# A cross-attention layer with LoRA on eight cores: one order list for five engines, or one list for each

## The edit

`ORDER`, `WINDOWS` and `attention_order` go, and so do the loops over the loads and the queries' pieces. Each engine gets a list of words of its own; a word with a count stands for the next steps of its kind, so the order within a kind is kept and the order between kinds is set separately on each engine. The loads of SyncE, the splits of ScalarE and VectorE and TensorE's query products are now in the lists too. A step of the queries is one block of 128 columns in place of a whole piece, and a step of the keys (`k`, and `kh`, `kl` for its two splits) is one half of the heads in place of both. The operations and their waits are the same; `pe.wait_ge(const_set, 3)` moves into `turn_max`. ScalarE, VectorE and GpSimd are rewritten in the same manner as the two engines shown.

```diff
--- before.py
+++ after.py
-KVAB_AFTER = 11
-QAB_AFTER = 15
-FOLD_AFTER = (14, 15)
-WINDOWS = {
-    "xa": [(-10.41, 9.63)],
...
-ORDER = attention_order()
+def steps(order):
+
+    seen, out = {}, []
+    for word in order.split():
+        kind, _, count = word.partition("*")
+        for _ in range(int(count or 1)):
+            out.append((kind, seen.setdefault(kind, 0)))
+            seen[kind] += 1
+    return out
+
+
+
+PE_ORDER = """
+q*36 fold q*18 fold q*5 fold*2 xa q*5 fold*2 xab fold k*8 fold v*3 k v*3 k*2 v*2 k v k*9 v*2 k*7 v*7 nat*2 k*2
+nat k*2 nat*2 v*3 nat v*7 nat v nat v*2 nat v turn v nat v nat v*2 nat v nat score v nat score v nat score*2 nat
+v score nat v turn score*2 v nat*2 score v score v nat score v score nat v score nat v*2 score nat score nat den
+score*2 pv score*2 turn nat score pv score*2 nat pv score nat*2 score*2 pv score*2 nat*2 score pv score nat
+score nat pv score*2 den score turn score o*2 score*2 o*2 score o score pv score*2 o*2 score oa pv score o score
+o score pv score*2 o score o score den score o oend o*4 oend pv den o*3 pv*2 o*4 oa o*6 oend o*3 oend
+"""
+
+ACT_ORDER = """
+xh*2 wqh xh wqh*2 xh wqh*2 xh wqh*5 kvab wqh xh wqh xh wqh*3 xh wqh qab kvh wqh kvh ch kvh*2 xah ch qh ch*2 qh
+ch*2 qh*2 kvh*3 ch kvh ch*4 kh*2 ch*4 vo ch kh*2 woh neg vo oab exp*5 neg exp*7 vo woh exp*5 neg exp*7 ath exp*3
+woh exp*2 woh exp*3 neg exp*4 ath exp woh exp woh exp*2 woh*2 exp*3 toh exp*5 ath*2 toh
+"""
+
+DVE_ORDER = """
+xl0 wql*10 kvabl wql*6 kva qabl kva*2 wql kva kvl*2 xal kva kvl*2 ql kva ql*3 kva kvl*3 kva kvl kl*2 max*3 kl
+max*3 kl max*16 oabl max*2 inv*4 max*2 norm max*4 atl max*2 inv*4 norm atl wol*3 tol wol inv*4 norm atl inv*4
+norm atl tol add*5
+"""
+
+POOL_ORDER = """
+xl*7 bl cl*16 one wol sum1*4 wol sum1*4 sum2*4 wol sum1 wol sum1*3 sum2*4 sum1*4
+"""
+
+SP_ORDER = """
+x*3 wq*2 x wq*2 x wq*4 kvab wq*3 x qab x*2 wq*3 wkv c wkv*2 wq wkv*2 c*5 wkv c*3 wkv c*4 wkv c q_st*3 c k_st c
+k_st*2 q_st k_st wo oab k_st max k_st*3 wo max wo*3 max wo*2 res wo max out*5
+"""
+
+PE_STEPS = steps(PE_ORDER)
+ACT_STEPS = steps(ACT_ORDER)
+DVE_STEPS = steps(DVE_ORDER)
+POOL_STEPS = steps(POOL_ORDER)
+SP_STEPS = steps(SP_ORDER)
+O_SEQ = list(range(2 * RH)) + [2 * k + m for m in range(2) for k in range(RH, KC)]
+ADD_LIST = [(b, m, c0, c1) for b in range(NB) for m in range(2) for c0, c1 in ADDS[b][m]]
...
         def _(sp):
-            for i, (n, c0, c1) in enumerate(WQ_PIECES):
...
-            for b, (c0, c1) in enumerate(K_COLS):
-                for k in range(KC):
...
-            for kind, u, i in ORDER:
+            for kind, n in SP_STEPS:
+                if kind == "x":
+                    sp.dma_start(x_raw[:, n, :], x_t[n]).then_inc(x_in[n], 16)
+                elif kind == "wq":
+                    i = n + ACT_LOADS
+                    w, c0, c1 = WQ_PIECES[i]
+                    sp.dma_start(wq_raw[w][:, c0:c1], wq[w % HALVES, w // HALVES, :, c0:c1]).then_inc(wq_in[i], 16)
+                elif kind == "kvab":
+                    sp.dma_start(bkv_raw[:, :], bkv).then_inc(kvab_in, 16)
+                    sp.dma_start(akv_raw[:, :], akv_t).then_inc(kvab_in, 16)
+                elif kind == "qab":
+                    sp.dma_start(a_raw[:, :, :], aq).then_inc(qab_in, 16)
+                    sp.dma_start(b_raw[:, :], bq).then_inc(qab_in, 16)
+                elif kind == "wkv":
+                    sp.dma_start(wkv_raw[:, :, n, :], wkv[n]).then_inc(wkv_in[n], 16)
+                elif kind == "c":
+                    b, k = n // KC, n % KC
+                    c0, c1 = K_COLS[b]
+                    sp.dma_start(ct_raw[:, k, c0:c1], ctx_t[k, :, c0:c1]).then_inc(ctx_in[b][k], 16)
+                elif kind == "max":
+                    h, b = UNITS[n]
+                    sp.wait_ge(m_neg, n + 1)
                     sp.dma_start(qst[STK:STM, h * JH:(h + 1) * JH, :, b, :].bitcast(F32)
                                  .rearrange("p j r q -> p (j r) q"),
...
         def _(pe):
+            q_parts = [(i, n, r) for i, (n, c0, c1) in enumerate(WQ_PIECES) for r in range(c0 // P, c1 // P)]
+
+            def query(m):
+                i, n, r = q_parts[m]
                 k, h = n // HALVES, n % HALVES
                 if k:
                     pe.wait_ge(x_lo_set, k)
                 else:
                     pe.wait_ge(x_lo_first, 1)
                 pe.wait_ge(wq_lo_set, i + 1)
-                for r in range(c0 // P, c1 // P):
-                    cols = slice(r * P, (r + 1) * P)
-
-                    mm3(q_dst(h, r), wq_hi[n][:, cols], wq_lo[n][:, cols], x_hi[:, k, :], x_lo[:, k, :],
-                        k == 0 and r % 2 == 0, False, shared=True)
-                for f in range(len(FOLD_AFTER)):
-                    if FOLD_AFTER[f] == n:
-                        fold(f)
+                cols = slice(r * P, (r + 1) * P)
+
+                mm3(q_dst(h, r), wq_hi[n][:, cols], wq_lo[n][:, cols], x_hi[:, k, :], x_lo[:, k, :],
+                    k == 0 and r % 2 == 0, False, shared=True)
 
             def xa_b():
...
-            def keys(b, k):
+            def keys(n):
+                b, k, h = n // (HALVES * KC), n // HALVES % KC, n % HALVES
                 if k == 0:
                     pe.wait_ge(xa_lo, 1)
                     if b:
                 pe.wait_ge(ct_lo_set, KC * b + k + 1)
                 pe.wait_ge(wkv_lo_set, k + 1)
                 c0, c1 = K_COLS[b]
-                for h in range(HALVES):
-                    cols = slice(h * P, (h + 1) * P)
-                    mm = mm3(ps[:, K_BANKS[HALVES * b + h], 0:c1 - c0], wkv_hi[:, 0, k, cols], wkv_lo[:, 0, k, cols],
-                             ct_hi[:, k, c0:c1], ct_lo[:, k, c0:c1], k == 0, k == KC - 1)
-                    if k == KC - 1:
-                        mm.then_inc(k_done, 1)
+                cols = slice(h * P, (h + 1) * P)
+                mm = mm3(ps[:, K_BANKS[HALVES * b + h], 0:c1 - c0], wkv_hi[:, 0, k, cols], wkv_lo[:, 0, k, cols],
+                         ct_hi[:, k, c0:c1], ct_lo[:, k, c0:c1], k == 0, k == KC - 1)
+                if k == KC - 1:
+                    mm.then_inc(k_done, 1)
 
             def natural(u, p):
...
             def turn_max(u):
+                pe.wait_ge(const_set, 3)
                 pe.wait_ge(max_done, PAIRS * (u + 1))
...
-            pe.wait_ge(const_set, 3)
-            for kind, u, i in ORDER:
-                if kind == "xa":
+            for kind, n in PE_STEPS:
+                if kind == "q":
+                    query(n)
+                elif kind == "xa":
                     x_a()
                 elif kind == "xab":
                     xa_b()
                 elif kind == "fold":
-                    fold(i)
...
```

More of the change, by code:

```diff
@@ L53 @@
 SLOTS = 4
+INV_PARTS = 4
 UNITS = [(0, 0), (1, 0), (0, 1), (1, 1)]
@@ L127, in attention_order @@
[L127 to L166, removed]
@@ L433, in _ @@
                         sp.wait_ge(v_done, VP)
-                    load_wo(u)
+                    load_wo(n)
                 elif kind == "q_st":
-                    stack_queries(i)
+                    stack_queries(n)
                 elif kind == "k_st":
-                    if u == 0 and i == 0:
+                    if n == 0:
                         sp.wait_ge(folded, KC)
-                    stack_keys(u, i)
-                elif kind == "o_ab_in":
+                    stack_keys(n // JH, n % JH)
+                elif kind == "oab":
                     sp.wait_ge(ones_set, 1)
@@ L448, in _ @@
                     sp.dma_start(b_raw[:, :], bo).then_inc(oab_in, 16)
-                elif kind == "res_in":
+                elif kind == "res":
                     sp.dma_start(res[:, :, :], x_rows.rearrange("b q n -> q b n")).then_inc(res_in, 16)
[L451 to L454, removed]
+                elif kind == "out":
+                    b, _, c0, c1 = ADD_LIST[n]
+                    sp.wait_ge(o_added, n + 1)
+                    sp.dma_start(out[b, :, c0:c1], res[:, b, c0:c1]).then_inc(out_stored, 16)
             sp.wait_ge(out_stored, 16 * (2 * NB + 1))
@@ L467, in _ @@
             pool.wait_ge(const_set, 3)
[L469 to L475, removed]
-            for kind, u, i in ORDER:
-                if kind == "c_lo":
-                    c0, c1 = K_COLS[u]
-                    pool.wait_ge(ct_hi_set, KC * u + i + 1)
-                    pool.tensor_tensor(ct_lo[:, i, c0:c1], ct_raw[:, i, c0:c1], ct_hi[:, i, c0:c1], ALU.subtract
-                                       ).then_inc(ct_lo_set, 1)
-                    if u == NB - 1 and i == KC - 1:
-                        pool.wait_ge(ct_lo_set, NB * KC)
-                        pool.wait_ge(folded, KC)
-                        pool.wait_ge(q_done, 2 * HALVES)
-                        pool.memset(one_row[:, :], 1.0).then_inc(ones_set, 1)
-                        pool.wait_ge(ones_set, 1)
-                if kind == "wo_lo" and u in WO_POOL:
@@ new lines, in _ @@
+            for kind, n in POOL_STEPS:
```

(152 more changed lines are left out.)

84 lines of the change are left out of this document (37 added, 47 removed).

## The program it belongs to

```python
def lora(x, W, A, B):                       # every projection, H = 1024, R = 16
    return x @ W + 2.0 * (x @ A @ B)
q = lora(x, Wq, Aq, Bq)                     # x   [16, 112, 1024], 32 heads of 32
k = lora(ctx, Wk, Ak, Bk)                   # ctx [16, 375, 1024], 8 heads of 32
v = lora(ctx, Wv, Av, Bv)
k, v = repeat(k, 4), repeat(v, 4)           # over heads
scores = einsum("bhqd,bhtd->bhqt", q, k) / sqrt(32)
attn = softmax(scores)
context = einsum("bhqt,bhtd->bhqd", attn, v)
out = x + lora(context, Wo, Ao, Bo)
```

## Where the time went without the edit

| | before |
|---|---|
| time, median of 3 (all) | 152.31 us (151.07, 161.06, 152.31) |
| span of the profiled execution, slowest core | 149.8 us |
| spans of the 8 cores | 145.7 to 149.8 us |
| TensorE busy (PE) | 138.5 us, 92% |
| VectorE (DVE), ScalarE (ACT), GpSimd (POOL) busy | 90.8, 75.7, 68.1 us |
| granted TensorE clock, median of die 0 and of die 1 | 0.955, 0.985 |
| DMA | 22.46 MB, mean 150 GB/s |

### Its profile

One profiled execution on the slowest core, in us unless ns is written; L12 is line 12 of the kernel. 1 busy time (PEld: TensorE's weight loads), 2 busy tenths in 40 slices (PEclk: granted clock), 3 DMA queues, 4 the chain that ended last, 5 costly groups with the idle time before them and its releaser, 6 DMA issues.

```text
span 149.8 us, 3057 instructions; the slowest of 8 cores (145.7 to 149.8 us)
## 1 busy us (share of the span) xinstructions
PE 138.5 (92%) x868; PEld 109.9 (73%) x868; DVE 90.8 (61%) x115; ACT 75.7 (51%) x141; POOL 68.1 (45%) x62
## 2 busy tenths in 40 slices
PE   4989999995999999949999999989999999999991
PEld 4889999984999999949998854523567365547870
DVE  0265646549993005664797779886799954757012
ACT  3376569956938120200855787642778574401000
POOL 3042411595544970000003868899669996700000
PEclk9999888999998889996899999977999999999999
DMA  2889999999729987970265929998000000022012
GB/s 77 236 263 267 284 345 287 334 287 285 230 54 196 195 167 182 190 155 15 49 144 122 279 35 266 279 296 215 7 0 4 0 0 0 0 66 61 0 59 64
DMA packets 13630, 22.46 MB, mean 150 GB/s; under 512 B 1816, under 2 KB 9208, under 8 KB 13616
## 3 DMA queue, kind: packets, MB, share of 16 engines
q1 hardware_dynamic: 13328, 22.02, 55.8%
q10 hardware_dynamic: 288, 0.26, 0.5%
HBM read 16.24 MB, written 0.92 MB: 115 GB/s over the span
## 4 chain that ended last, share of the span: by engine, by line
PE 64%; SPq 11%; DVE 6%; DMA 6%; issue 5%; POOL 4%; ACT 1%; DVEq 0%; ACTq 0%
PE ps L512 12%; PE ps L514 12%; PE ps L513 12%; PE ps L608 7%; PE ps L661 7%; PE ps L648 6%; SPq L419 6%; SPq L410 4%; POOL prob_sum L504 4%; DMA wq_raw<-wq 3%; PE ps L680 3%; DMA k_stack<-k_stage_lo 3%; DVE wkv_lo L882 2%; DVE wkv_raw L877 2%; DVE q_stage_lo L911 1%
## 5 line engine op out<-in xcount | busy, mean ns | idle before, releaser
L951 DVE TENSOR_REDUCE maxima<-ps 112x2 f32<-112x750 f32 x32 | 29.3, 937 | 21.1 <-PE ps L608 20.8
L498 POOL TENSOR_TENSOR prob_sum<-probs 125x448 f32<-125x448 f32 x16 | 20.4, 1295 | 28.9 <-ACT probs L854 27.4
L854 ACT ACTIVATE probs<-ps 125x448 f32<-125x448 f32 x48 | 25.0, 542 | 14.1 <-PE ps L648 13.8
L608 PE MATMUL ps<-k_stack,q_stack 96*112 96x376 f32 x64 | 17.8, 360 | 2.8 <-DMA k_stack<-k_stage_lo 1.9
L480 POOL TENSOR_TENSOR ctx_lo<-ctx_raw,ctx_hi 128x376 fp32r<-128x376 f32 (+1 forms) x16 | 16.0, 1032 | 8.5 <-ACT ctx_hi L779 8.3
L512 PE MATMUL ps<-x_hi,wq_hi 128*128 128x224 f32 x64 | 18.7, 292 | 0.5 <-DVE wq_lo L905 0.5
L513 PE MATMUL ps<-x_lo,wq_hi 128*128 128x224 f32 x64 | 18.6, 291 | 0.0
L514 PE MATMUL ps<-x_hi,wq_lo 128*128 128x224 f32 x64 | 18.6, 291 | 0.0
L648 PE MATMUL ps<-q_stack,k_stack 97*125 97x448 f32 x48 | 17.8, 394 | 0.6 <-ACT probs L854 0.5
L905 DVE TENSOR_TENSOR wq_lo<-wq_raw,wq_hi 128x512 fp32r<-128x512 f32 (+1 forms) x17 | 11.6, 685 | 8.6 <-ACT wq_hi L769 8.4
L958 DVE RECIPROCAL inverse<-ps 128x112 f32<-128x112 f32 x16 | 12.1, 814 | 6.9 <-PE ps L680 6.9
(11 more groups left out here) (87 smaller groups left out, 289.9 us busy)
## 6 DMA issues: line engine op xcount, KB each, us to landing
wo_raw<-wo SPq DMA_DIRECT2D x8, 512.0 KB, 7.4
wq_raw<-wq SPq DMA_DIRECT2D x15, 256.0 KB, 7.9
wkv_raw<-wkv SPq DMA_DIRECT2D x8, 256.0 KB, 8.9
q_stack<-q_stage_hi SPq DMA_DIRECT2D x8, 224.0 KB, 3.4
ctx_raw<-ctx_t SPq DMA_DIRECT2D x8, 188.0 KB, 8.8
ctx_raw<-ctx_t SPq DMA_DIRECT2D x8, 187.0 KB, 8.7
x_raw<-x_t SPq DMA_DIRECT2D x8, 112.0 KB, 7.4
q_stack<-q_stage_lo SPq DMA_DIRECT2D x4, 224.0 KB, 3.8
```

What stands on the lines that cost most here:

```text
L498: pool.tensor_tensor(prob_sum[:, j, :], probs[:, first % SLOTS, j, :], probs[:, (first + 1) % SLOTS, j, :], ALU.add).then_inc(sum_half, 1)
L608: mm = pe.matmul(ps[0:NQ, NAT_BANKS[n % 2][e], 0:NTE], qst[0:STK, h * JH + j, r, b, :], kst[0:STK, h * JH + j, cols], start=True, stop=True)
L854: act.activation(probs[:, n % SLOTS, j, :], ps[0:TR, S_BANKS[(NS * u + i) % 2], 0:QH], ACT.Exp, scale=SM).then_inc(exp_done, 1)
L951: dve.tensor_reduce(maxima[:, u % 2, 2 * i:2 * i + 2], ps[0:NQ, bank:bank + 2, off:off + NT], AX.X, ALU.max).then_inc(max_done, 1)
```

## Timing with the edit

Change in run time: -4.4%.

| | before | after |
|---|---|---|
| time, median | 153.03 us (151.07 to 161.06, 4 executions) | 145.4 us (144.96 to 145.97, 4 executions) |
| ratio to before | 1 | 0.956, interval 0.948 to 0.965 |
| profiled execution, span of the slowest core | 149.8 us | 143.3 us |
| spans of the 8 cores | 145.7 to 149.8 us | 141.1 to 143.3 us |
| TensorE busy in it | 138.5 us, 92% | 134.4 us, 94% |

The change is 4.4% faster. In some executions of a kernel the cores of a die run at a lower granted clock and the time is some per cent longer; such executions are left out of every ratio and mean here. Busy times of VectorE and ScalarE hardly move; GpSimd's falls by 2.0 us. From the page after, core 0: busy times, and TensorE's busy share in 40 slices of the span (in tenths).

What follows compares the result with a forecast made beforehand. TensorE was taken to bound the kernel, 138.5 of 149.8 us busy. Waits of 3.5 us less about 1.3 lost gave some 2.2 us gain; from undisturbed 151.1 and 152.3 us that gave 149.6 us, range 146.8 to 153.0.

Steps and rivals of the forecast that it cites:

- Only idle time can be given back: Whole kernel: the change leaves TensorE's matmuls alone and moves them, so it can only give back or add TensorE idle time.
- Folds and x times A: Between 28 and 70 us: TensorE's waits of 1.1 us in LoRA folds and 0.5 us for x times A mostly go.
- I keep about 1.3 of the 3.5 us as lost: At the key stack: issue about 3 us later, mostly filled, loses about 1.3 of 3.5 us of open waits.
- The nine value steps: Before the first key stack's issue: 9 value steps among the first keys take about 4.8 us of TensorE.
- the direction of the filler: Before the natural scores: the new list holds over more of the values' products, against the 1.9 us key-stack wait.
- After 70 us there is little to win.: TensorE idles 1.0 us from 90 to 110, 0.6 from 110 to 130; some 3 of 3.5 us follow the last matmul.
- The 2.2 us: Predicted whole gain: 3.5 us of TensorE waits between 28 and 70 us, less about 1.3 us lost.
- The strongest way to the other side: The 32 VectorE maxima start 3 us later, filler runs out, later score units shift: about 155 us; slower by over 2% 0.14.

## Looking back

### Why the prediction missed the size

The prediction was 149.6 us, a gain of 2.2 us; the change took 145.4 us, 4.4% less than before. The gain is idle time of TensorE, filled by a new order on all five engines. The prediction missed more than half of it because it took the time behind the first unit's maxima as it stood. With the new lists only up to that point the kernel took 0.982 of the time before, with all of them 0.956. On cores with a mean granted clock of at least 0.998 ("full-clock cores") the span is 146.9, 144.6 and 141.7 us: 2.3 us come with the part ahead of that point, 2.9 us with the part behind it.

- **Only idle time can be given back.** This held. On full-clock cores TensorE's idle time up to 124 us fell from 9.8 us (core 5 before) to 4.8 us (core 1 after): 3.3, 4.2, 1.5 and 0.8 us in the stretches from 0, 30, 68 and 100 us, against 4.4, 0.2, 0.3 and 0.0 us. That is 4.9 us, beside 5.2 us between the means of full-clock cores.
- **Folds and x times A, 1.6 us "should mostly go".** They went in the whole change. With the new order up to the queries' low-rank product alone the kernel took 0.997 of the time, and the fold wait was there, at 1.8 us; it goes only when the keys and values behind it are reordered too. A price was left out of the sum: on the two cores compared, the idle time of the first 30 us grew by 1.1 us, and three of the eight cores after ran at a granted clock of 0.50 for some 3 us behind it. How large the price is on average stays open, as the other full-clock cores after idle 3.2 to 3.5 us there.
- **"I keep about 1.3 of the 3.5 us as lost" at the key stack.** Mis-sized: nothing was lost. The nine value steps were put at 4.8 us, but their matmuls start 0.12 us apart and a step has three, so nine steps take 3.2 us. The first key stack was issued 1.1 us later on core 0 (49.4 instead of 48.3 us), not 3. And TensorE had waited for the last quarter of the stack, not for the first: its last part was issued 1.8 us earlier, as one stack of queries and one context load stand between the key stacks where two stacks of queries stood. Core 5 before, then core 1 after:

```profile
62.00 0.58 SPq L419 DMA_DIRECT2D k_stack<-k_stage_lo  x1
...
60.22 0.58 SPq L361 DMA_DIRECT2D k_stack<-k_stage_lo  x1
```

  The prediction also had the direction of the filler wrong. It had the new list hold over more value steps for the time before the natural scores; in fact 12 key and 9 value steps stand between the last product for the first key stack and the first natural scores, against 8 and 16. The new list does more products ahead of the first natural scores (28 key and 18 value steps, against 24 and 16) and ahead of the first transposed maxima (32 value steps, against 28), not fewer.
- **"After 70 us there is little to win."** This is the step that failed, and it is worth more than the whole predicted gain: 2.9 us of full-clock cores. The prediction read 1.0 and 0.6 us of idle time in two windows behind 90 us and added none of it. But work can be moved between stretches. From the start of VectorE's reciprocals of the second unit's denominators to the end, every core took 43.8 to 43.9 us before and 41.5 to 41.9 us after. With the lists new only up to the second unit's denominators, and the old order behind them, that last stretch took 42.2 us: most of its gain came without a new order in it. The new order does seven more of the transposed score steps ahead of those denominators (31 instead of 24), 1.4 us at 0.20 us each, in time that TensorE had spent waiting for VectorE's maxima. The part behind the first maxima also had to be reordered to keep what the part ahead of it had won: with the first part new and the rest old, idle time from 68 to 100 us rose from 1.5 to 2.4 us.
- **The 2.2 us look right for the first part by luck.** With the new lists up to the first unit's maxima alone, full-clock cores gained 2.3 us. But the whole wait at the key stack went (2.5 us on core 5 before), where the prediction kept 1.3 us as lost, and some 0.9 us came back as idle time behind it, which the prediction did not have. The sum has a slip of 0.1 us as well: the mean of 151.1 and 152.3 us less 2.2 is 149.5 us.
- **Busy time hides waits.** In the kernel with the first part new and the rest old, TensorE's matmuls of 0.28 us start 0.12 us apart when nothing holds them. Before a wait the last one covers 0.16 us of it as busy:

```profile
70.32 0.29 PE L477 MATMUL ps<-wkv_hi,ctx_hi 128*125 128x256 f32 x1
70.44 0.28 PE L478 MATMUL ps<-wkv_lo,ctx_hi 128*125 128x256 f32 x1
70.56 0.28 PE L479 MATMUL ps<-wkv_hi,ctx_lo 128*125 128x256 f32 x1
71.18 0.58 PE L572 MATMUL ps<-k_stack,q_stack 96*112 96x376 f32 x2 [0.35 <-DVE maxima L921]
```

  The wait reads 0.35 us and cost about 0.5 (0.62 from start to start, less 0.12). The Trainium skill, "Trainium Kernel Development and Optimization", section "Performance Expectations", calls matmul busy time a bad metric for how close a kernel is to roofline, because matmuls are pipelined; the overlap in this trace agrees.
- **The granted clock was not in the sum.** The time is that of the slowest of 8 cores, and most executions have a core that lost some clock. The slowest core took 149.5 us before and 143.6 after on average, 2.6 and 1.9 us above the full-clock mean. So some 0.7 us of the gain lies in cores that lost clock. That fewer gaps mean fewer slow stretches fits the two kernels with long gaps, where only TensorE's list was exchanged (mean granted clock of all cores 0.96 and 0.95, against 0.986 before and 0.993 after), but was not tried by itself.
- **The strongest way to the other side** (maxima start 3 us later, filler runs out, 155 us) was half seen: the first maximum started 1.8 us later on full-clock cores (56.8 instead of 55.0 us), and filler did run out in the kernel with the new first part and the old rest. In the whole change the later part was reordered to match, and it did not.

What stays open: how much each step of TensorE's list behind the first maxima is worth alone, the seven score steps above all. One step was isolated, on VectorE: with the split of the output's low-rank matrices put back in front of the second unit's `attn_lo`, full-clock cores took 143.4 instead of 141.7 us, and the stretch behind the second unit's reciprocals 42.7 instead of 41.7 us. So it is worth 1.3 to 1.7 us to do that split earlier, among the maxima.

### What to carry to other kernels

Where several in-order engines feed each other, the idle time of the busiest one bounds what a new order can win over the whole program, but not stretch by stretch: steps can be moved out of a full stretch into an idle one, and filler spent in one gap is missing in the next. So add up the work that may fill and the work that must, over the whole program. Change the lists of all engines together. Here a new list for the middle of TensorE's program beside four old ones cost 8.3%, and an old one beside four new ones 11.7%, while all five together won 4.4%. Look for steps with no deadline (here a 1.8 us split of weights) that stand ahead of a step with one.

### What was unexpected of the hardware

- Short gaps cost clock on some cores. On core 2 before, TensorE was idle for 1.2 of the 3 us from 34 to 37 us, and the 3 us behind it ran at a mean granted clock of 0.52, near the 1.2 GHz level, fully busy; core 5, which waited as long for the same two things (1.1 and 0.5 us), kept 1.00. A gap of the same size can cost nothing or some 1.5 us (3 us at half the clock), core by core.

```profile
34.00:37.00 3.00, 1.80 (x11) 1.42 (x12) 2.94 (x6) 1.74 (x5) 1.83 (x2) 1.00 1.00 283
37.00:40.00 3.00, 3.00 (x12) 3.00 (x11) 3.00 (x5) 3.00 (x8) 1.10 (x1) 0.52 0.93 279
```

- Six cores ran at 0.81 for 10 to 15 us in the profiled execution of before. None did in that of after, although the change keeps TensorE busier (94% against 92%), nor in those of the six other kernels. Whether the order has a part in that was not tried.
- The same VectorE operation took different times in different places: the split of `b` (32 x 1024) 1.22 us at 82 us, where GpSimd was idle for most of it, and 2.06 us at 105 us, where GpSimd was adding exponentials; the split of `a` 0.55 and 1.06 us. Whether GpSimd's work at the same time is the reason was not tried.
